# Cross-feature tower: first tile's rows of 18 small tables picked on chip, and the second filter split in halves

## The diff under test

Tile 0's fields of the 18 small tables are no longer gathered. Each such table is loaded whole, ten rows to a partition, three tables to a unit, by 12 tables' loads on SyncE's queue ahead of the second filter and by six on ScalarE's queue. TensorE spreads the ids over the partitions, VectorE turns them into flags of one and zero, TensorE multiplies flags and tables in float32 (two halves, accumulated, 160 columns each), which leaves five candidate rows per id, and VectorE masks and sums those into the tile. The 14 other fields are gathered as before. The second filter comes in two transfers; its split is done later, half of it ahead of the first layer and half inside group 0 on VectorE. ScalarE's banks are now the first four of a chunk and VectorE's the last four. Some small casts move from VectorE to ScalarE, and 14 passes without use stand where 18 stood.

```diff
-WARM_UPS, WARM_AFTER = 18, 28
-LO_CHUNKS, LO_RING = 8, 3
+WARM_UPS, WARM_AFTER = 14, 11
...
+ROWS_PART, ROWS_HALF, HALVES = 10, 5, 2
+UNIT, UNITS = 3, ((0, 8), (7, 10), (10, 9), (21, 1), (24, 1), (29, 1))
+SPREAD_PARTS, MAGIC = 112, 1.5 * 2 ** 23
+ACT_UNITS = (4, 5)
+PICKED = tuple(first + i * step for first, step in UNITS for i in range(UNIT))
+FETCHED = tuple(f for f in range(FIELDS) if f not in PICKED)
+PIECES, HALF_PIECES = 8, 4
+SPLIT_AT = {0: 4, 1: 5, 3: 6, 5: 7}
+HIGHS_EARLY = 2
...
+            loads = []
+            for i, f in enumerate(unit_fields(u)):
+                src = tables[f].rearrange("(p r) d -> p (r d)", r=ROWS_PART)
+                dst = unit_tables[u][:, i * table_cols:(i + 1) * table_cols]
+                parts = table_parts(f)
+                cuts = (0, SPREAD_PARTS, parts) if parts > SPREAD_PARTS else (0, parts)
+                loads += [(src[a:b, :], dst[a:b, :]) for a, b in zip(cuts, cuts[1:])]
+            return loads
...
-            sp.dma_start(w1_raw[:, :, :], w1.rearrange("(h m) n -> m h n", m=MAPS)).then_inc(w1_in, 16)
-
+            for u in range(len(UNITS)):
+                if u not in ACT_UNITS:
+                    for src, dst in table_loads(u):
+                        sp.dma_start(dst, src).then_inc(table_in[u], 16)
             sp.dma_start(dense_sb[:, :, :], dense.rearrange("(t p) f -> p t f", p=P)).then_inc(dense_in, 16)
             repeated = bass.AP(w_top1.tensor, w_top1.offset + 2 * P * HID1, [[0, 3], [HID1, DENSE], [1, HID1]])
             sp.dma_start(wt1_d[:, :], repeated).then_inc(dense_in, 16)
+            w1_rows = w1.rearrange("(h m) n -> m h n", m=MAPS)
+            sp.dma_start(w1_raw[:, 0:FIELDS // 2, :], w1_rows[:, 0:FIELDS // 2, :]).then_inc(w1_in, 16)
+            sp.dma_start(w1_raw[:, FIELDS // 2:FIELDS, :], w1_rows[:, FIELDS // 2:FIELDS, :]).then_inc(w1_in_late, 16)
...
-            for f in range(FIELDS):
+            for f in FETCHED:
                 gather(0, f)
...
+                if chunk == 0:
+                    pe.wait_ge(w1_lo_ready, i + 1)
+                products_bank(chunk, i, ps_act[k % ACT_RING], act_full)
...
+                if chunk == 0:
+                    pe.wait_ge(w1_lo_ready, HALF_PIECES + i + 1)
+                products_bank(chunk, HALF_PIECES + i, ps_dve[k % DVE_RING], dve_full)
...
+            pe.wait_ge(id_steps, 2)
+            for u in range(len(UNITS)):
+                for i, f in enumerate(unit_fields(u)):
+                    last = nc.tensor.matmul(unit_banks[u][:, i * P:(i + 1) * P], halves[:, f:f + 1].to_broadcast([P, P]), ident_r[:, :],
+                                            start=True, stop=True)
+                last.then_inc(id_spread, 1)
+            for u in range(len(UNITS)):
+                pe.wait_ge(table_in[u], 16 * len(table_loads(u)))
+                pe.wait_ge(flagged, HALVES * (u + 1))
+                for i, f in enumerate(unit_fields(u)):
+                    parts = slice(0, table_parts(f))
+                    for half in range(HALVES):
+                        flags_at, rows_at = (half * UNIT + i) * P, (i * HALVES + half) * ROWS_HALF * DIM
+                        last = nc.tensor.matmul(unit_banks[u][:, i * ROWS_HALF * DIM:(i + 1) * ROWS_HALF * DIM],
+                                                unit_flags[u][parts, flags_at:flags_at + P],
+                                                unit_tables[u][parts, rows_at:rows_at + ROWS_HALF * DIM],
+                                                start=half == 0, stop=half == HALVES - 1)
+                last.then_inc(candidates, 1)
             pe.wait_ge(pick_ready, 2)
...
             pe.wait_ge(wt1_d_steps, 2)
-            pe.wait_ge(w1_hi_ready, 1)
-            pe.wait_ge(w1_lo_ready, LO_CHUNKS)
+            pe.wait_ge(picked, 1)
             pe.wait_ge(most_gathered, 16 * WARM_AFTER)
             def keep_warm(passes):
                 for _ in range(passes):
-                    nc.tensor.matmul(ps_dve[0][:, :], ident_r[:, :], w1_hi[:, 0:BANK], start=True, stop=True)
+                    nc.tensor.matmul(ps_dve[0][:, :], ident_r[:, :], pick[:, :, :].rearrange("p k n -> p (k n)"),
+                                     start=True, stop=True)
             keep_warm(WARM_UPS)
...
+            for u in ACT_UNITS:
+                for src, dst in table_loads(u):
+                    act.dma_start(dst, src).then_inc(table_in[u], 16)
...
-            for i in range(LO_CHUNKS):
+            nc.scalar.activation(wt1_d_hi[:, :], wt1_d[:, :], ACT.Copy)
+            nc.scalar.activation(wt1_d_r[0:DENSE_LO_AT, :], wt1_d[0:DENSE_LO_AT, :], ACT.Copy).then_inc(wt1_d_steps, 1)
...
                 cols = slice(i * BANK, (i + 1) * BANK)
-                if i >= LO_RING:
-                    act.wait_ge(w1_lo_ready, i - LO_RING + 1)
-                nc.scalar.activation(ps_dve[i % LO_RING][:, :].bitcast(f32r), w1_flat[:, cols], ACT.Copy).then_inc(lo_staged, 1)
-            nc.scalar.activation(w1_hi[:, :], w1_flat, ACT.Copy).then_inc(w1_hi_ready, 1)
-            act.wait_ge(dense_turned, 1)
-            nc.scalar.activation(dense_t[:, :], banks[3][0:DENSE_ROWS, 0:BATCH], ACT.Copy).then_inc(dense_ready, 1)
+                act.wait_ge(w1_in, 16)
+                nc.scalar.activation(w1_hi[:, cols], w1_flat[:, cols], ACT.Copy).then_inc(w1_hi_ready, 1)
...
             x_high_part(0)
             tail_high_part(0)
+            for i in range(HIGHS_EARLY):
+                w1_high(i)
             evacuate(0)
+            for i in range(HIGHS_EARLY, HALF_PIECES):
+                w1_high(i)
...
+            dve.wait_ge(ids_in, 16)
+            nc.vector.tensor_scalar(fifths[:, :], ids_sb[:, 0, :], 1.0 / ROWS_HALF, -(ROWS_HALF - 1) / (2.0 * ROWS_HALF),
+                                    ALU.mult, ALU.add).then_inc(id_steps, 1)
+            dve.wait_ge(id_steps, 1)
+            nc.vector.tensor_scalar(halves[:, :], fifths[:, :], MAGIC, -MAGIC, ALU.add, ALU.add).then_inc(id_steps, 1)
+            dve.wait_ge(id_steps, 2)
+            nc.vector.scalar_tensor_tensor(out=row_in_half[:, :], in0=halves[:, :].bitcast(f32), scalar=-float(ROWS_HALF),
+                                           in1=ids_sb[:, 0, :], op0=ALU.mult, op1=ALU.add).then_inc(id_steps, 1)
+            dve.wait_ge(index_made, 2)
+            for u in range(len(UNITS)):
+                dve.wait_ge(id_spread, u + 1)
+                for half in range(HALVES):
+                    at = half * UNIT * P
+                    nc.vector.tensor_scalar(unit_flags[u][:, at:at + UNIT * P], unit_banks[u][:, 0:UNIT * P],
+                                            half_index[:, half:half + 1], None, ALU.is_equal).then_inc(flagged, 1)
+            dve.wait_ge(id_steps, 3)
+            nc.vector.tensor_tensor(out=row_mask[:, :, :], in0=row_in_half[:, :].unsqueeze(2).to_broadcast([P, FIELDS, ROWS_HALF]),
+                                    in1=row_index[:, :].unsqueeze(1).to_broadcast([P, FIELDS, ROWS_HALF]),
+                                    op=ALU.is_equal).then_inc(id_steps, 1)
...
+            dve.wait_ge(id_steps, 4)
+            for u in range(len(UNITS)):
+                first, step = UNITS[u]
+                fields = slice(first, first + (UNIT - 1) * step + 1, step)
+                rows = unit_masked[u % 2][:, 0:UNIT * ROWS_HALF * DIM].rearrange("p (i s d) -> p i s d", i=UNIT, s=ROWS_HALF)
+                dve.wait_ge(candidates, u + 1)
+                if u >= 2:
+                    dve.wait_ge(picked, u - 1)
+                nc.vector.tensor_tensor(out=rows, in0=unit_candidates(u),
+                                        in1=row_mask[:, fields, :].unsqueeze(3).to_broadcast([P, UNIT, ROWS_HALF, DIM]),
+                                        op=ALU.mult).then_inc(masked, 1)
+                dve.wait_ge(masked, u + 1)
+                nc.vector.tensor_reduce(out=emb[:, 0, fields, :], in_=rows.rearrange("p i s d -> p i d s"),
+                                        axis=mybir.AxisListType.X, op=ALU.add).then_inc(picked, 1)
...
-            for i in range(LO_CHUNKS):
+            def w1_low(i):
                 cols = slice(i * BANK, (i + 1) * BANK)
-                dve.wait_ge(lo_staged, i + 1)
-                nc.vector.tensor_tensor(out=w1_lo[:, cols], in0=w1_flat[:, cols], in1=ps_dve[i % LO_RING][:, :],
+                if i < HALF_PIECES:
+                    dve.wait_ge(w1_hi_ready, i + 1)
+                else:
+                    dve.wait_ge(w1_in_late, 16)
+                    nc.vector.tensor_copy(w1_hi[:, cols], w1_flat[:, cols]).then_inc(w1_hi_late, 1)
+                    dve.wait_ge(w1_hi_late, i - HALF_PIECES + 1)
+                nc.vector.tensor_tensor(out=w1_lo[:, cols], in0=w1_flat[:, cols], in1=w1_hi[:, cols].bitcast(f32),
                                         op=ALU.subtract).then_inc(w1_lo_ready, 1)
...
                         chunk_bank(chunk - BEHIND, s % STEPS_CHUNK)
+                    if g == 0 and s in SPLIT_AT:
```

(121 more changed lines are left out.)

## What the kernel has to compute

```
e = stack([tbl_f[ids[:, f]] for f in range(32)], axis=1)   # 512 x 32 fields x 32; tables of 1000 to 125000 rows
prev = e                                                   # two layers, filters of 128 maps each
for W in (filter_0, filter_1):
    z = einsum("bhd,bmd->bhmd", e, prev).reshape(b, h * m, d)
    prev = relu(einsum("bpd,pn->bnd", z, W[0]))            # kept: outs.append(prev)
h = concatenate([sum(concatenate(outs, 1), -1), dense_ctx], 1)   # 256 + 16 columns
h = relu(h @ W_top1 + b_top1); h = relu(h @ W_top2 + b_top2); y = h @ W_top3
```

## Baseline

| what | value |
|---|---|
| median of 3 runs | 924.05 us |
| profiled execution, its own time | 924.25 us |
| its span | 922.4 us |
| TensorE matmul busy (PE) | 872.2 us, 95% |
| VectorE busy (DVE) | 759.8 us, 82% |
| ScalarE busy (ACT) | 767.4 us, 83% |
| GpSimd busy (POOL) | 737.5 us, 80% |

### Profiler output for the unedited kernel

One profiled execution on the slowest core, in us unless ns is written; L12 is line 12 of the kernel. 1 busy time (PEld: TensorE's weight loads), 2 busy tenths in 40 slices (PEclk: granted clock), 3 DMA queues, 4 the chain that ended last, 5 costly groups with the idle time before them and its releaser, 6 DMA issues.

```text
span 922.4 us, 14311 instructions
## 1 busy us (share of the span) xinstructions
PE 872.2 (95%) x3869; PEld 708.4 (77%) x3869; DVE 759.8 (82%) x2373; ACT 767.4 (83%) x2459; POOL 737.5 (80%) x608
## 2 busy tenths in 40 slices
PE   1279999999999999999999999999999999999998
PEld 0158888888888788888888878888888878888874
DVE  3238888898888988988888989888888998888892
ACT  1379988999898889998988889989888889898862
POOL 6778888988888889888888888877777767776670
PEclk9999999999999999999999999999999999999999
DMA  6000000000000000000000000000000000000000
GB/s 180 13 11 4 4 3 4 4 4 3 4 3 4 3 3 4 4 3 4 2 4 4 4 4 4 3 2 1 2 1 0 1 1 1 1 0 1 1 1 0
DMA packets 9356, 6.94 MB, mean 8 GB/s; under 512 B 4266, under 2 KB 7946, under 8 KB 9275
## 3 DMA queue, kind: packets, MB, share of 16 engines
q0 software_dynamic: 4096, 2.11, 1.5%
q1 hardware_dynamic: 4021, 3.35, 1.3%
q10 hardware_dynamic: 1158, 0.57, 0.2%
HBM read 6.02 MB, written 0.00 MB: 7 GB/s over the span
## 4 chain that ended last, share of the span: by engine, by line
PE 89%; DVE 4%; POOL 3%; issue 2%; ACT 1%; DMA 1%
PE bank L316 24%; PE bank L320 24%; PE bank L317 24%; PE bank L296 3%; PE bank L307 3%; PE bank L308 3%; PE bank L310 3%; POOL sb_emb L212 3%; DVE sb_acc L737 2%; PE bank L422 1%; PE bank L288 1%; PE bank L386 1%; PE bank L302 1%; DVE sb_w0m L715 1%; PE bank L377 1%
## 5 line engine op out<-in xcount | busy, mean ns | idle before, releaser
L541 ACT ACTIVATE sb_prod<-bank,sb_emb 128x128 f32<-128x128 f32 x2048 | 577.0, 376 | 87.8 <-PE bank L320 84.4
L737 DVE SCALAR_TENSOR_TENSOR sb_acc<-bank,sb_emb,sb_acc 128x128 f32<-128x128 f32 x1792 | 503.4, 343 | 49.2 <-PE bank L320 48.6
L316 PE MATMUL bank<-sb_w_hi,sb_c_hi 128*128 128x512 f32 x1024 | 403.7, 394 | 2.4 <-DVE sb_acc L737 1.7
L320 PE MATMUL bank<-sb_w_hi,sb_c_lo 128*128 128x512 f32 x1024 | 399.7, 390 | 0.0
L317 PE MATMUL bank<-sb_w_lo,sb_c_hi 128*128 128x512 f32 x1024 | 399.3, 390 | 0.0
L221 POOL TENSOR_TENSOR sb_gpair<-sb_prod 128x1024 f32<-128x1024 f32 x128 | 307.5, 2402 | 110.3 <-ACT sb_prod L541 110.3
L316 PEld LDWEIGHTS bank<-sb_w_hi,sb_c_hi 128*128 128x128 f32 x1024 | 192.5, 188 | 43.8 <-DVE sb_acc L737 3.2
L320 PEld LDWEIGHTS bank<-sb_w_hi,sb_c_lo 128*128 128x128 f32 x1024 | 192.2, 188 | 41.6 <-DVE sb_c_lo L673 0.4
L317 PEld LDWEIGHTS bank<-sb_w_lo,sb_c_hi 128*128 128x128 f32 x1024 | 192.7, 188 | 40.0
L224 POOL TENSOR_TENSOR sb_gsum<-sb_gpair 128x512 f32<-128x512 f32 x128 | 175.9, 1374 | 10.0
L212 POOL DMA_INDIRECT sb_emb<-tbl,sb_ids x128 | 123.1, 961 | 28.2 <-issue 14.8
(11 more groups left out here) (96 smaller groups left out, 409.2 us busy)
## 6 DMA issues: line engine op xcount, KB each, us to landing
sb_emb<-tbl,sb_ids POOLq DMA_INDIRECT x128, 2.4
sb_wt<-W_top SPq DMA_DIRECT2D x2, 512.0 KB
sb_w0m<-w_a ACTq DMA_DIRECT2D x1, 256.0 KB
sb_w0m_b<-w_b ACTq DMA_DIRECT2D x1, 256.0 KB
sb_wt_d<-W_top SPq DMA_DIRECT2D x1, 96.0 KB
sb_ids<-ids SPq DMA_DIRECT2D x1, 64.0 KB, 3.1
sb_dense<-dense_ctx SPq DMA_DIRECT2D x1, 32.0 KB
sb_w0t<-w_a ACTq DMA_DIRECT2D x1, 24.0 KB
```

Source lines behind the costliest of these rows:

```text
L316: nc.tensor.matmul(bank[:, :], hi, w1_hi[:, cols], start=True, stop=False)
L320: nc.tensor.matmul(bank[:, :], lo, w1_hi[:, cols], start=False, stop=True).then_inc(full, 1)
L541: last_product = nc.scalar.activation(prod[:, k % PROD_RING, cols], bank[:, cols], ACT.Copy, scale=emb[:, t, h, d0 + c:d0 + c + 1])
L737: nc.vector.scalar_tensor_tensor(out=so_far, in0=bank[:, j * MAPS:(j + 1) * MAPS], scalar=emb[:, t, h, d:d + 1], in1=before, op0=ALU.mult, ...
```

## A guess before measuring

GpSimd's string of gathers was taken to bound the start, with the pick chain replacing it: first transposes 14 us earlier, about 1 us given back for the filter's split, so 924 - 13 = 911 us, between 904 and 918.

## Timing with the edit

Run time went down by 1.0%.

The kernel after takes 914.58 us, the median of four runs (913.69 to 915.19), against 923.95 us before (923.68 to 924.15). The ratio is 0.990, with a 95% interval from 0.9887 to 0.9910. The profiled execution is the shortest of the four, 913.69 us, and its span, from the first to the last instruction, is 911.8 us.

The account below looks back on a forecast made before the run.

Parts of the forecast that it names:

- The sign: Whole kernel: faster by over 0.2% at chance 0.93, within 0.2% at 0.02, slower at 0.05.
- the end of the picks: Start of the kernel: VectorE's last mask and sum, at 0.7 us each, end at 27.5 us.
- GpSimd's string of gathers holds the start: Start of the kernel before: one gather about every 1.25 us from 4.11 us; first real transposes only at 47.73 us.
- a saving at the start reaches the end nearly whole: From the first transposes on, TensorE bounds the groups as before, so time saved earlier comes off the end nearly whole.
- 14 gathers would end at 21.6 us: GpSimd, tile 0: 4.11 + 14 x 1.25 = 21.6 us for the string's end, landing at 24.0.
- the tables would be in by about 15 us: Table loads at the start: 2.6 MB at up to 294 GB/s, about 9 us more, in by about 15 us.
- the float32 matmuls would end at 26 us: TensorE, picks: 36 matmuls, 21 us at the slow pace, about half when fast; begun at 10 us, ended at 26.
- VectorE's last mask and sum end 1.5 us behind the matmuls, at 27.5 us: VectorE, end of picks: last mask and sum cost 0.7 us each after matmuls ending at 26 us, giving 27.5.
- 14 passes take 3.5 us: TensorE, ahead of the first real transposes: 14 idle passes take 3.5 us, where 18 took 6.83 us.
- The forecast start of the first transposes, 33.5 us: TensorE, `turn(0)`: 27.5 us, then about 2.5 us of corrections and splits and 3.5 us of passes; 14 us earlier.
- splitting half of the filter ahead of the first layer gives back about 1 us: Second filter, between transposes and first layer: loses about 1 us; the half inside group 0 lies in VectorE's empty time.

## Looking back

### Why the prediction was right about the gain, and which step missed

The prediction was 911 us, between 904 and 918; 914.58 was measured. It forecast 13 us of gain, and 9.4 came. The sign held, and so did the mechanism, that the gathers hold the start and that the picks (the tables' candidate rows, masked and summed on VectorE) then set it. One step, the end of the picks, was wrong in its reason.

- **That GpSimd's string of gathers holds the start: right, and it is the main cause of the gain.** With 18 of tile 0's 32 gathers left out of the kernel before, their fields set to zero, nothing picked in their place, and the passes without use waiting for 11 gathers, not 28, it took 913.75 us against 924.23. In the change the start of the groups moved from 55.85 to 45.21 us and the end moved with it, 10.6 us in the profiled executions; the medians differ by 9.4.
- **That a saving at the start reaches the end nearly whole: right.** From the first product on, both kernels take 866.6 us, and so does the kernel after with three picks moved forward.
- **That 14 gathers would end at 21.6 us: right**, 21.55.
- **That the tables would be in by about 15 us: wrong by almost 3 us.** It took the best rate seen before, 294 GB/s, for the whole of them. In the kernel after the rate by stretch was (window and its length in us, then PE, PEld, DVE, ACT, POOL busy, granted clock, DMA share, GB/s):

```profile
5.00:10.00 5.00, 5.00 (x23) 5.00 (x23) 4.03 (x8) 1.28 (x1) 3.78 (x5) 1.00 1.06 270
10.00:15.00 5.00, 5.00 (x22) 4.79 (x22) 2.59 (x6) 0.28 (x1) 3.78 (x5) 1.00 0.91 244
15.00:20.00 5.00, 3.97 (x28) 3.73 (x29) 2.12 (x6) 1.51 (x5) 3.78 (x5) 1.00 0.88 216
```

  TensorE waited until 17.76 us for the fourth of the six units' tables. The tables' loads also put the first filter's last piece back, from 13.3 us before to 17.7; with no tables loaded it landed at 11.6.
- **That the float32 matmuls would end at 26 us: wrong in the safe direction.** They ended at 22.9. The last units' twelve instructions of 160 columns follow each other in 1.63 us, 0.14 us each, where the prediction had 0.3 at the slow pace and half of it at the fast.
- **That VectorE's last mask and sum end 1.5 us behind the matmuls, at 27.5 us: this is the step that failed.** It took the picks to keep pace with the matmuls. VectorE's program has the wait for the first filter ahead of all picks, so it idled 5.15 us with candidates ready, began at 19.33 and did six of them in a row, about 1.58 us apart, to 28.86, 5.9 us behind the matmuls. With three picks moved ahead of that wait and nothing else, the kernel took 909.9 us. That the picks' end came only 1.4 us later than forecast is luck: matmuls that ended 3.1 us early made up for most of the 4.4 us that were missing behind them. The sum over five rows was also undersized: 0.97 us where 0.7 was assumed, a price read from an addition of two tiles. The Trainium skill, in "VectorE: DVE Perf Modes", section "Rules for kernel authors", calls this kind of reduction VectorE's slowest operation. Of the two operations of a pick the trace agrees: the sum takes 0.97 us, against 0.66 us for the product over the same 480 elements a partition.
- **That 14 passes take 3.5 us: too short.** They took 4.80 us, 0.34 us each, with the granted clock at 0.55 in the stretch in which they began, after TensorE had stood idle from 23.9 to 29.2 us. The 18 passes of the kernel before, 6.83 us, give 5.3 us for 14. The forecast start of the first transposes, 33.5 us, became 36.4: 1.4 us from the picks' end and 1.3 us from the passes, the rest small.
- **That splitting half of the filter ahead of the first layer gives back about 1 us: about right.** From the transposes to the first product it took 8.82 us, against 8.12 before and 8.11 with all of the split ahead of the passes: 0.7 us. The other half, inside group 0, shows no cost in the equal 866.6 us. Splitting all of it ahead of the start instead gave 918.77 us.

So the gain is that of taking gathers off the path, and the picks then set the start in their place. Of the 9.4 us, 5.2 are left when the whole second filter is split ahead of the start (918.77 us), and the later split is worth the other 4.2. In the kernel before that split was done at 30.25 us, while the gather that the passes waited for landed at 40.8 us, so by itself the later split should have gained nothing there; this was not run. Without any pick the kernel took 903.48 us: the picks and the loads that they need take back 11.1 us.

### What to carry to other kernels

When one engine's string of transfers holds the start, price what stands next behind it: here leaving out 18 gathers was worth 10.5 us by itself, and 20.8 us in the kernel whose filter split was moved as well (903.48 us, nothing picked). For work that replaces a transfer, look for the wait that stands ahead of it in its engine's program, not only for its own time: VectorE idled 5.15 us ahead of picks that were ready. And loads that are put at the head of a queue delay what stood there: the first filter's last piece was issued 4.7 us later behind the eleven loads of six tables on ScalarE's queue, and landed 4.4 us later.

### What the runs showed that was not expected

The column of TensorE's granted clock shows a fall at the start of the kernel after, and none in the kernel before. The windows of the kernel after, columns as above:

```profile
25.00:30.00 5.00, 0.62 (x4) 0.37 (x4) 4.37 (x8) 0.74 (x2) 3.78 (x5) 0.77 0.68 176
30.00:35.00 5.00, 3.41 (x9) 2.78 (x10) 3.38 (x8) 2.14 (x5) 3.78 (x5) 0.55 0.08 10
35.00:40.00 5.00, 4.74 (x22) 3.17 (x21) 2.14 (x3) 3.23 (x7) 3.21 (x4) 1.00 0.10 13
```

The mean is 0.77 and then 0.55, so the lower level, 1.2 of 2.4 GHz, for about half of the first window and nine tenths of the second, behind an idle stretch of 5.3 us, and it is back at 1.00 when the passes end. The Trainium skill, "TensorE: Matmul & The Clock Gate", section "What's actually happening", says that the slow state is the default and that activity releases it. The rise from 0.55 to 1.00 during the passes agrees. But the column did not show every slow stretch: in the kernel without picks it reads 1.00 over the first 45 us, and yet 14 passes took 6.29 us, 0.45 us each, where later ones follow at 0.23. In the kernel before it reads 1.00 as well, while 18 passes took 6.83 us, 0.38 us each.

The last layers can run slow as well. In the profiled execution of the kernel after with the whole second filter split ahead of the start, 922.62 us where the other three took 918.24 to 918.82, the windows of the end read:

```profile
905.00:910.00 5.00, 4.25 (x19) 3.46 (x20) 0.00 (x0) 0.70 (x2) 0.00 (x0) 0.79 0.00 0
910.00:915.00 5.00, 3.93 (x10) 1.33 (x10) 0.00 (x0) 1.48 (x5) 0.00 (x0) 0.50 0.00 0
915.00:920.80 5.80, 3.77 (x19) 2.92 (x17) 0.00 (x0) 1.00 (x3) 0.00 (x0) 0.73 0.00 0
```

From its first product to the end it took 920.8 - 49.74 = 871.1 us instead of 866.6, which is about what it is longer than the other three. The kernel after had 1.00 and 0.99 there in its profiled execution. Without picks the last two windows read 0.78 and 0.92, and from the first product to the end it took about 868 us. Whether the same explains the longest execution of the kernel with three picks moved forward, 913.48 us where the others took 909.25 to 910.27, is not shown, as that execution has no trace; why the clock falls in one execution and not in another stays open.
